# Runge-Kutta sums written by VectorE into TensorE's bank pairs, and GRU input products of two steps as three split passes

## The diff under test

GRU: the input matrix and x are split into a high and a low fp32r part (ScalarE copies the high part, VectorE and GpSimd subtract for the low part). The input products of steps 2p-1 and 2p are made together, 256 columns wide, as high*high + high*low + low*high; half of them (18 instructions) go between two steps' hidden products. The two steps' gates lie side by side in the same banks. Step 0 and step 31 keep the fp32 products. TensorE's and VectorE's loops are unrolled.

Runge-Kutta: the PSUM banks become one tensor, so that VectorE can write a sum to two banks in one instruction. y1, the y2 sum and the z sum are written there, and TensorE adds its products on top; the three additions of y1, y2 and z by identity are gone. The q2 term of z, a VectorE sum before, is a TensorE product with a scaled identity. VectorE's order changes: the y2 sum for the third evaluation now comes behind the first z sum and waits for the bank pair to be read.

```diff
+            def pair_input(pair, outputs):
...
+                pe.wait_ge(x_low_ready.sem, x_low_ready.at(pair, 0))
+                for m in outputs:
+                    k, j = m // 2, m % 2
+                    for c in range(C):
+                        for low_w, low_x in ((0, 0), (0, 1), (1, 0)):
+                            w = w_ih_low[c][:, m * P:(m + 1) * P] if low_w else w_ih_high[:, c, m * P:(m + 1) * P]
+                            mm(gru_bank(k, 2 * pair - 1)[:, 2 * j * B:2 * (j + 1) * B], w, x_part(low_x, pair)[:, c, :],
+                               start=(j == 0 and c == 0 and low_w + low_x == 0), stop=(k == 2 and c == C - 1 and low_w == 1), skip_group_check=True)
...
+            one_input(0, range(6))
+            gru_hidden(0)
+            pair_input(1, range(6))
+            for pair in range(1, T // 2):
+                for half, t in enumerate((2 * pair - 1, 2 * pair)):
+                    gru_hidden(t)
+                    if pair + 1 < T // 2:
+                        pair_input(pair + 1, range(3 * half, 3 * half + 3))
+                    else:
+                        one_input(T - 1, range(3 * half, 3 * half + 3))
+            gru_hidden(T - 1)
...
# GpSimd
+            def x_low(pair):
+
+                pool.wait_ge(x_high_ready.sem, x_high_ready.at(pair, 0))
+                pool.tensor_tensor(x_part(1, pair), x_pair(pair), x_part(0, pair).bitcast(F32), ALU.subtract).then_inc(x_low_ready.sem, 1)
...
             for t in range(T):
+                if t % 2 == 1 and t // 2 + 3 < T // 2:
+                    x_low(t // 2 + 3)
                 add_state(t, t % 2)
...
# ScalarE
+            def x_high(pair):
+
+                act.activation(x_part(0, pair), x_pair(pair), ACT.Copy).then_inc(x_high_ready.sem, 1)
...
                     for c in range(C):
-                        act.activation(gate_r[:, c, :], bank[4 * par][:, c * B:(c + 1) * B], ACT.Sigmoid, bias=bsum[:, c:c + 1]).then_inc(r_ready.sem, 1)
+                        act.activation(gate_r[:, c, :], gru_bank(0, t)[:, of_step(c, t)], ACT.Sigmoid, bias=bsum[:, c:c + 1]).then_inc(r_ready.sem, 1)
+                    if par == 1 and i + 3 < T // 2:
+                        x_high(i + 3)
...
# TensorE, Runge-Kutta
                 couple(t, 0, even)
                 pe.wait_ge(y1_ready.sem, y1_ready.at(t, 1))
-                add_tile(odd, ident[:, :], net["y1"], True)
                 add_tile(odd, q0_ident, q_of[0], False)
                 couple(t, 1, odd)
                 pe.wait_ge(y2_ready.sem, y2_ready.at(t, 2))
-                add_tile(even, ident[:, :], net["y2"], True)
                 add_tile(even, q1_ident, q_of[1], False)
                 couple(t, 2, even)
-                pe.wait_ge(z_ready3.sem, z_ready3.at(t, 4))
-                add_tile(odd, ident[:, :], net["z"], True)
+                pe.wait_ge(z_ready3.sem, z_ready3.at(t, 3))
+                add_tile(odd, q2_ident, q_of[2], False)
                 if t > 0:
                     turn_out(t - 1)
                 couple(t, 3, odd)
...
# VectorE, Runge-Kutta
+            def pair_of(k):
+
+                return banks[:, k:k + C, 0:B]
...
-                mix(net["y1"], p0, EXTRA[1]["p0"], x_now, y1_ready)
                 mix(net["y2"], p0, EXTRA[2]["p0"], x_now, y2_ready)
+                if t > 0:
+                    dve.wait_ge(q_raw_ready.sem, q_raw_ready.at(t - 1, C))
+                mix(pair_of(2), p0, EXTRA[1]["p0"], x_now, y1_ready)
                 cubed(t, 0)
                 raised(t, 0)
 
                 dve.wait_ge(y2_ready.sem, y2_ready.at(t, 1))
-                mix(net["y2"], q_of[0], EXTRA[2]["q0"], net["y2"], y2_ready)
                 mix(z_sum, p0, EXTRA[3]["p0"], x_now, z_ready3)
+                dve.wait_ge(q_ready.sem, q_ready.at(t, 2 * C))
+                mix(pair_of(0), q_of[0], EXTRA[2]["q0"], net["y2"], y2_ready)
                 cubed(t, 1)
                 dve.wait_ge(z_ready3.sem, z_ready3.at(t, 1))
                 mix(z_sum, q_of[0], EXTRA[3]["q0"], z_sum, z_ready3)
                 raised(t, 1)
 
                 dve.wait_ge(z_ready3.sem, z_ready3.at(t, 2))
-                mix(z_sum, q_of[1], EXTRA[3]["q1"], z_sum, z_ready3)
+                dve.wait_ge(q_ready.sem, q_ready.at(t, 3 * C))
+                mix(pair_of(2), q_of[1], EXTRA[3]["q1"], z_sum, z_ready3)
                 cubed(t, 2)
-                dve.wait_ge(q_ready.sem, q_ready.at(t, 3 * C))
-                dve.wait_ge(z_ready3.sem, z_ready3.at(t, 3))
-                mix(z, q_of[2], EXTRA[3]["q2"], z_sum, z_ready3)
                 raised(t, 2)
```

More of the change, by code:

```diff
@@ L304, in sem @@
             return Signal(ctx.enter_context(nc.semaphore(name)), per)
-        bank = [ctx.enter_context(nc.psum_tensor(f"bank{i}", [P, 512], F32)) for i in range(8)]
+        banks = ctx.enter_context(nc.psum_tensor("banks", [P, 8, 512], F32))
+        bank = [banks[:, i, :] for i in range(8)]
         y_bank = bank[4:6]
@@ L353, in build, with x_part, x_pair, gru_bank @@
         h_buf = view("h_buf", 0, 512).rearrange("p (s c b) -> p s c b", s=2, c=C)
+        w_ih_high = w_out[:, :, :, :].rearrange("p s n k -> p (s n k)")[:, 0:C * 3 * D].rearrange("p (c n) -> p c n", c=C)
+        w_ih_low = [xm2_high[:, :, :].rearrange("p c n -> p (c n)")[:, 0:3 * D], xm2_low[:, :, :].rearrange("p c n -> p (c n)")[:, 0:3 * D]]
+        def x_part(low, pair):
+            return (xm_low if low else xm_high)[:, :, pair % 2 * 2 * B:(pair % 2 + 1) * 2 * B]
+        def x_pair(pair):
+            return x_feat[:, :, 2 * pair - 1:2 * pair + 1, :].rearrange("p c t b -> p c (t b)")
+        def gru_bank(k, t):
+            return bank[4 * ((t + 1) // 2 % 2) + k]
+        def of_step(j, t):
+            return slice((2 * j + (t + 1) % 2) * B, (2 * j + (t + 1) % 2 + 1) * B)
         gate_r = view("gate_r", 512, 256).rearrange("p (c b) -> p c b", c=C)
@@ L393, in build @@
         drive_of = (net["drive0"], net["drive1"])
-        q0_ident, q1_ident, minus_ident = view("q0_ident", 7424, P), view("q1_ident", 7552, P), view("minus_ident", 7680, P)
+        q0_ident, q1_ident, minus_ident, q2_ident = (view(n, 7424 + P * k, P) for k, n in enumerate(("q0_ident", "q1_ident", "minus_ident", "q2_ident")))
         assert 1024 + 256 * len(names) <= 7424
@@ L427, in build @@
         h_ready, x_added = sem("h_ready", 2), sem("x_added", 1)
+        w_high_ready, w_low_ready, x_high_ready, x_low_ready = sem("w_high_ready"), sem("w_low_ready"), sem("x_high_ready", 1), sem("x_low_ready", 1)
         plain_in, kept_out, kept_in = [sem(f"plain_in{i}") for i in range(4)], sem("kept_out"), sem("kept_in")
@@ L462, in build @@
         p_ready, p_raw_ready, p_scaled_ready, q_scaled_ready = (sem(n, k) for n, k in (("p_ready", 1), ("p_raw_ready", 1), ("p_scaled_ready", 1), ("q_scaled_ready", 3)))
-        y1_ready, y2_ready, z_ready3 = (sem(n, k) for n, k in (("y1_ready", 1), ("y2_ready", 2), ("z_ready3", 4)))
+        y1_ready, y2_ready, z_ready3 = (sem(n, k) for n, k in (("y1_ready", 1), ("y2_ready", 2), ("z_ready3", 3)))
+        opened = sem("opened")
         p_sum_ready = sem("p_sum_ready", 3)
@@ L661, in lower @@
                 pool.tensor_tensor(split[:, n % SLOTS, 1, :], w, split[:, n % SLOTS, 0, :].bitcast(F32), ALU.subtract).then_inc(low_split.sem, 1)
+            def x_low(pair):
+                pool.wait_ge(x_high_ready.sem, x_high_ready.at(pair, 0))
+                pool.tensor_tensor(x_part(1, pair), x_pair(pair), x_part(0, pair).bitcast(F32), ALU.subtract).then_inc(x_low_ready.sem, 1)
+            x_low(1)
+            x_low(2)
             for t in range(T):
+                if t % 2 == 1 and t // 2 + 3 < T // 2:
+                    x_low(t // 2 + 3)
                 add_state(t, t % 2)
@@ L730, in _ @@
             sum_out(T - 1)
-        mod_bank = (bank[4], bank[7], bank[6], bank[5])
+        mod_bank = bank[4:8]
         def set_fill(pe, name):
@@ L770, in _, with one_input, gru_hidden @@
             pe.wait_ge(set_dve.sem, SET_DVE)
[L772 to L781, removed]
+            def one_input(t, outputs):
+                for m in outputs:
+                    k, j = m // 2, m % 2
+                    for c in range(C):
+                        mm(gru_bank(k, t)[:, of_step(j, t)], w_ih[:, c, m * P:(m + 1) * P], x_feat[:, c, t, :],
+                           start=(j == 0 and c == 0), stop=(k == 2 and c == C - 1), skip_group_check=True)
+            def pair_input(pair, outputs):
+                if pair == 1:
+                    pe.wait_ge(w_high_ready.sem, C)
+                    pe.wait_ge(w_low_ready.sem, C)
+                pe.wait_ge(x_low_ready.sem, x_low_ready.at(pair, 0))
+                for m in outputs:
+                    k, j = m // 2, m % 2
+                    for c in range(C):
+                        for low_w, low_x in ((0, 0), (0, 1), (1, 0)):
+                            w = w_ih_low[c][:, m * P:(m + 1) * P] if low_w else w_ih_high[:, c, m * P:(m + 1) * P]
```

(43 more changed lines are left out.)

## The computation

```
def cell(h, x):                                # L0, 32 steps
    gi = x @ W_ih + b_ih
    gh = h @ W_hh + b_hh
    r = sigmoid(i_r + h_r);  z = sigmoid(i_z + h_z)
    n = tanh(i_n + r * h_n)
    return (1.0 - z) * n + z * h

def _derivative(q, p, drive, coupling, bias):  # L3, 32 steps of _rk4_step
    i_couple = tanh(q) @ coupling.T
    dq = q - q ** 3 / 3.0 - p + drive + i_couple + bias
    dp = EPSILON * (q + ALPHA - BETA * p)

def _rk4_step(q, p, drive, coupling, bias):
    dq1, dp1 = _derivative(q, p, ...)
    dq2, dp2 = _derivative(q + 0.5*DT*dq1, p + 0.5*DT*dp1, ...)
    dq3, dp3 = _derivative(q + 0.5*DT*dq2, p + 0.5*DT*dp2, ...)
    dq4, dp4 = _derivative(q + DT*dq3, p + DT*dp3, ...)
    q_next = clip(q + DT/6 * (dq1 + 2*dq2 + 2*dq3 + dq4));  p_next likewise
```

## Where the time went without the edit

| what | value |
|---|---|
| median of 3 | 1867.19 us |
| profiled execution, its time and its span | 1868.17 us, 1866.4 us |
| PE, DVE, ACT, POOL busy in the span | 94%, 64%, 45%, 21% |
| GRU stage (first input product to last hidden product) | 18.6 to 192.5 us |
| second and third layer | up to about 1612 us |
| Runge-Kutta stage | from about 1612 us to the end |
| one Runge-Kutta step (30 rows of the clip of p, L1810, in 1620 to 1850 us) | 7.67 us |
| DMA share 100 to 150 us, 150 to 200 us | 0.68, 0.92 |
| granted TensorE clock 1605 to 1615 us (PE busy 5.98 of 10 us) | 0.50 |
| granted TensorE clock 1630 to 1640 us (PE busy 9.77 of 10 us) | 1.00 |

### Profiler output for the unedited kernel

The page is one execution under the profiler, slowest core; times in us unless marked ns, Lnnn a source line. Parts: engine busy times, 40 slices in busy tenths (PEclk is TensorE's granted clock), DMA queues, the critical chain, the costliest instruction groups (busy, mean ns, idle before and its releaser), DMA issues.

```text
span 1866.4 us, 36855 instructions
## 1 busy us (share of the span) xinstructions
PE 1759.2 (94%) x15111; PEld 1470.0 (79%) x15111; DVE 1188.9 (64%) x2671; ACT 847.3 (45%) x1852; POOL 386.1 (21%) x276
## 2 busy tenths in 40 slices
PE   8999899899999999999999999999999965799998
PEld 7999788678778877877887788778778853699998
DVE  3444344475856756684676677476746656688887
ACT  3355453354345335434543443454344321377776
POOL 0156200040013004000400310040022004133333
PEclk9999999999999999999999999999999986799999
DMA  8068544243243324334332433333233200000000
GB/s 322 0 251 313 225 149 146 78 171 134 70 158 136 136 68 181 114 114 159 115 135 89 161 136 114 120 129 136 91 140 132 91 9 1 1 19 18 21 19 21
DMA packets 43615, 215.71 MB, mean 116 GB/s; under 512 B 4332, under 2 KB 12232, under 8 KB 22472
## 3 DMA queue, kind: packets, MB, share of 16 engines
q1 hardware_dynamic: 43136, 213.40, 31.2%
q10 hardware_dynamic: 328, 0.18, 0.0%
HBM read 188.01 MB, written 25.56 MB: 114 GB/s over the span
## 4 chain that ended last, share of the span: by engine, by line
PE 66%; DVE 13%; issue 9%; POOL 5%; ACT 4%; DMA 2%; SPq 0%; POOLq 0%; ACTq 0%; DVEq 0%
PE bank L848 24%; PE bank L914 14%; PE bank L897 6%; DVE arena L1568 4%; PE bank L787 4%; PE bank L777 4%; POOL arena L724 2%; PE bank L991 2%; PE bank L938 2%; PE bank L888 2%; PE bank L838 2%; PE bank L983 1%; PE bank L1016 1%; PE bank L1007 1%; PE bank L827 1%
## 5 line engine op out<-in xcount | busy, mean ns | idle before, releaser
L848 PE MATMUL bank<-xm_high,w_ring 128*128 128x512 f32 x1024 | 337.9, 401 | 8.6 <-DVE xm_low L1595 4.2
L1222 ACT ACTIVATE arena<-bank,col 128x512 f32<-128x512 f32 x256 | 173.9, 689 | 308.5 <-PE bank L848 308.4
L848 PEld LDWEIGHTS bank<-xm_high,w_ring 128*128 128x128 f32 x1024 | 194.2, 190 | 55.2 <-ACT arena L1222 5.4
L671 POOL TENSOR_TENSOR rstd<-spread,minus_half 128x4 f32<-128x4 f32 x24 | 24.3, 1012 | 949.1 <-DVE spread L1504 749.4
L848 PE MATMUL bank<-xm_low,w_ring 128*128 128x512 f32 x512 | 201.1, 393 | 0.0
L671 POOL TENSOR_TENSOR rstd<-ss,minus_half 128x32 f32<-128x32 f32 x32 | 172.8, 5429 | 111.1 <-DVE ss L1601 111.1
L914 PE MATMUL bank<-split,w_out 128*128 128x512 f32 x768 | 190.0, 398 | 0.2 <-issue 0.2
L1568 DVE STREAM_TRANSPOSE arena<-arena 32x512 f32<-32x512 f32 x256 | 179.9, 703 | 4.9
L914 PEld LDWEIGHTS bank<-split,w_out 128*128 128x128 f32 x768 | 140.1, 188 | 35.9 <-issue 6.8
L848 PE MATMUL bank<-w_ring,xm_high 128*128 128x512 f32 x512 | 161.4, 396 | 0.0
L1222 ACT ACTIVATE arena<-bank 128x512 f32<-128x512 f32 x176 | 103.7, 594 | 123.3 <-PE bank L848 78.1
(11 more groups left out here) (157 smaller groups left out, 3200.2 us busy)
## 6 DMA issues: line engine op xcount, KB each, us to landing
w_ring<-w_parts SPq DMA_DIRECT2D x128, 1024.0 KB, 6.0
w_out<-w_parts SPq DMA_DIRECT2D x32, 1024.0 KB, 4.8
w_parts<-split SPq DMA_DIRECT2D x40, 512.0 KB, 3.5
arena<-in_L_cond_qkv_w SPq DMA_DIRECT2D x12, 512.0 KB, 11.0
arena<-in_x SPq DMA_DIRECT2D x4, 1024.0 KB, 8.6
out_x<-arena SPq DMA_DIRECT2D x32, 128.0 KB, 1.7
arena<-in_L_cond_out_w SPq DMA_DIRECT2D x1, 2048.0 KB, 9.9
arena<-in_L_cond_ffn_w SPq DMA_DIRECT2D x4, 512.0 KB, 7.4
```

What stands on the lines that cost most here:

```text
L671: pool.tensor_tensor(dst, src, minus_half[:, 0:n], ALU.pow).then_inc(dst_ready.sem, 1)
L848: last = mm(ps[:, :], narrow(c, n), wide(c, w), start=((c, n, w) == (0, 0, 0)), stop=((c, n, w) == last_pass))
L1222: act.activation(dst, ps[:, 0:width], func, **kw).then_inc(ring.emptied_sem["act"], 1)
```

## Timing with the edit

Change in run time: -0.27%.

The changed kernel takes 1862.83 us (median of 15 runs, 1859.84 to 1864.73), the kernel before 1867.17 us (1865.95 to 1869.12): a ratio of 0.9973, 95% interval 0.9966 to 0.998. It is faster by 4.3 us where 13 were forecast.

What follows compares the result with a forecast made beforehand. GRU steps were taken as bound by TensorE until it waits for the new state, Runge-Kutta steps by equally long TensorE and VectorE-tanh-coupling chains. 1867 - 7 (GRU) - 6 (Runge-Kutta) = 1854 us, range 1844 to 1862.

Steps and rivals of the forecast that it cites:

- The limit of a GRU step: GRU stage: input products 0.6 us less per step, only some 0.27 us counts before TensorE waits for state; 31 times, 8 us.
- The new splits fit into idle time: GRU stage: the new work of splitting fits into idle time; nothing was taken off the 8 us for it.
- The weight transfers: GRU stage: weight pieces' transfers are close behind (7.70 us in the chain) and may take some back: 7 us counted, not 8.
- The Runge-Kutta stage: Fourth evaluation's chain starts about 0.34 us earlier; 0.2 us per step, 32 times: 6 us. Most of TensorE's 0.9 us lies beside.
- The rival with a slow TensorE: Runge-Kutta stage: less busy TensorE granted 0.50 of its clock, four 0.89 us couplings double: plus 114 us, 1974 us; slower: 0.04.

Runs made afterwards that it cites:

- both edits: The whole change plus the 3 MB load cut between weight pieces and GpSimd's low part of x for 16 of 256 columns from the third pair: 1855.15 us, ratio to before 0.9935.

## Afterwards

### Why the prediction was right on one half and wrong on the other

The forecast was 1854 us (1844 to 1862), 7 us from the GRU and 6 from the Runge-Kutta stage. Measured were 1862.83 us. The main cause: the GRU half gave nothing. Alone it took 1867.06 us (before 1866.57 beside it), while the Runge-Kutta half alone took 1859.83. In the GRU stage 31 steps shorter by 0.26 us would bring 8.1 us, but a first gap with all 36 split products, VectorE's waits for GpSimd, a stall behind the weight transfers and a step partly at half clock took back 9.2 us. With the 3 MB weight load cut into parts that alternate with the small weight pieces, and the low part of x made for 16 of 256 columns only, the whole change took 1855.15 us (before 1867.13 beside it), and the stage from the first hidden product to the second layer was 6.8 us shorter than before, instead of 1.4 us longer.

- **The limit of a GRU step: right.** It was said that TensorE would soon wait for the new state, so that of 0.6 us saved in a step only about 0.27 count. Undisturbed steps went from 5.36 to 5.10 us. A split product of 256 columns was put at 116 ns and took 119.
- **"The new splits fit into idle time": wrong, the step that failed.** The forecast took it that ScalarE's and GpSimd's new work to split x would cost nothing. GpSimd has idle time in a step, but its low part of x (1.3 us) came at the moment when VectorE multiplies the gate z and the state h. That product took 1.13 us instead of 0.42 and ended 0.28 us behind GpSimd's instruction. In the profiled run six steps in the stretch of the weight splits took 5.64 us instead of 5.10, 3.2 us together. Before, GpSimd's weight splits were over when VectorE came to it (one ran 0.03 us into it), and it took 426 ns on average. With the low part cut to 16 of 256 columns the product took 426 ns on average again and the kernel 1856.95 us. The Trainium skill, on the page "SBUF — State Buffer", section "SBUF: two separate sides", says that a VectorE operation with two SBUF inputs and a GpSimd operation that reads SBUF take one port pair as "an exclusive lock, not a bandwidth split". The trace agrees: z and h lie in SBUF, the product that began second ended behind GpSimd's instruction, and VectorE's operation with one input in PSUM and one in SBUF (L1524) kept its mean of 347 ns beside GpSimd's splits.
- **The weight transfers: seen, but mis-sized.** The forecast took off 1 us for them. The 3 MB load of the output and feed-forward weights goes to the queue in one piece, the 512 KB pieces of split weights behind it, and ScalarE, which makes these pieces and the gates in one order, stands still until a buffer for the next piece (a slot) has been sent: 6.9 us of waits instead of 3.3 before. Around that wait two steps took 12.84 us instead of 10.20, which holds one more collision and 0.52 us of ScalarE's copy of the high part of x, a new split that stood between the late weight split and the gate. The granted clock then was 0.51 from 142.1 to 145.4 us, and the next 24 hidden instructions took 4.37 us instead of 2.94. The two together are 2.6 and about 1.5 us. The kernel before lost 0.4 us to the same load; that its slower steps came later to the slots is the likely reason, not a tested one. With the load spread alone the waits fell to 0.2 us and the kernel took 1858.65. The Trainium skill, on the page "DMA: Bandwidth & Descriptors", section "Queues, rings and completion order", says that on each engine the descriptors of a ring are consumed in order; that agrees with pieces that stay behind the load for 9.46 us, against a median of 4.2 us to landing.
- **The first pair: not in the forecast.** All 36 split products stand in one gap, which took 6.99 us: 1.9 us over a step of 5.10. Spreading the load and cutting the low part do not touch it.
- **The sum for the GRU stage** in the profiled run: 31 steps of 5.10 are 158.1 us, plus 1.9, 3.2, 2.6 and 1.5 are 167.3; measured are 167.2 from the first hidden product to the last (21.87 to 189.06 in the timeline). Before, 31 steps of 5.36 us are 166.2, and 166.7 were measured (23.05 to 189.76). The other 0.9 of the 1.4 us lie at the end of the stage: from the last hidden product to the second layer it is 19.8 us instead of 18.9. ScalarE's last weight split waits there for a transfer until 195.33 us, when the sum of the last state and x has been ready since 194.91. With the load spread it is 19.0.
- **The Runge-Kutta stage: right in size, and in place by a little more than half.** 0.2 us a step were forecast, all of it in the fourth evaluation; steps went from 7.61 to 7.42 us. From the third next q to the fourth it became 0.11 us shorter, where VectorE's wait for GpSimd's p sum fell from 0.41 to 0.25 us. The other 0.08 lie one evaluation earlier, where VectorE no longer adds the q2 term. This is read from the traces; no run tried the parts of this half one by one. The removed 0.9 us of TensorE's work lay beside the chain through tanh and VectorE, as said. This half alone brought 6.7 us where 6 were forecast.
- **The rival with a slow TensorE did not come.** The forecast feared that a less busy TensorE would be granted half its clock in the Runge-Kutta stage. Between 1640 and 1840 us the granted clock was 1.00, with TensorE busy for 188 us of 200 instead of 195.

Open: alone, the halves bring -6.7 and +0.5 us, the whole change -4.3. The 2 us between lie near the spread of the runs; the profiles alone differ by up to 1.6 us in when the first hidden product comes. What decides about the half clock is also open: behind an idle time of 2.85 us of TensorE's weight load the hidden products took 4.37 us, and with the low part cut short, behind one of 2.71 us, they took 2.94. With both edits the GRU half is worth about 5 us (12.0 in all, less 6.7), but that kernel leaves out most of the low part of x; that a full low part can be made without the collision is not shown.

### What to carry to other kernels

Work that is moved to an engine with idle time has to fit in at its moment too: look up which operations of other engines run then, and how long the same operation takes with and without it. A recurrence that gets faster comes sooner to the waits of its side work, so read how close a transfer already is to the engine that does both, and keep a large load out of the queue in front of small urgent ones. Where two engines' chains are of equal length, as in the Runge-Kutta steps, most of the work taken from one of them is worth nothing (0.9 us taken from TensorE, 0.19 us gained); count the places where its chain alone ended the wait.

### What the runs showed of the hardware that was not expected

VectorE's wait for GpSimd is not shown as idle time: the product of two SBUF tensors stands with 1.13 us busy instead of 0.42, and only its mean (633 against 426 ns over 25) gives it away. TensorE was granted half its clock, the lower of its two levels, for a few microseconds behind a single stop: after an idle time of 2.85 us of the weight load 24 instructions took 4.37 us, with a granted clock of 0.99 from 135 to 142 us, 0.51 from 142.1 to 145.4 and 1.00 from 145.5 to 150. With the GRU half alone the idle time was 3.50 us and the same instructions took 4.58.
